# One product for both heads' softmax sums, taken in the batch's last tile, and one output projection for two batches

### What does this kernel compute?

```python
def _L0_xattn_ref(queries, keys, values, bias, w_out):
    q = _split_heads(queries, H); k = _split_heads(keys, H); v = _split_heads(values, H)
    logits = jnp.einsum('bhqd,bhkd->bhqk', q, k) + bias
    weights = jax.nn.softmax(logits * (1.0 / np.sqrt(hd)), axis=-1)
    attn = jnp.einsum('bhqk,bhkd->bhqd', weights, v)
    combined = attn.transpose(0, 2, 1, 3).reshape(B, Sq, H * hd)
    return combined @ w_out
...
x = x + jnp.tanh(g_xattn[0]) * _L0_xattn_ref(_layernorm(x, axis=-1), ctx_1024, ctx_1024, fside_1x16xSxS2_0, L0_xattn_w_out)
```

### What was edited?

A second column of ones stands beside each pair's values, so the product with the values gives the sums twice. The head masks keep one copy for each head, one plane then holds everything after the planes are added, and one product of `o_sum` replaces two of `o_mask`. It now needs `add_heads` first. `own_heads` moves from tile 5 to tile 4 on ScalarE, `add_heads` from tile 6 to tile 5 on GpSimd, ahead of `queries(b + 1, (3, 4))`, and `spread_sums` from the end of tile 5 to tile 6 on TensorE, after the first third. The projection and the update of the residual are made once for two batches, with 112 columns in place of 56.

```diff
-VS = PAIR + 1
+VS = PAIR + 2
...
-        r_inv = sb("r_inv", [P, 2, S])
+        r_inv = sb("r_inv", [P, 2, 2, S])
...
-        spread_sb = sb("spread_sb", [P, 2, P])
+        spread_sb = sb("spread_sb", [P, P])
...
+                    if b > 0 and t == 5:
+                        add_heads(b - 1)
                     if 0 < b < B - 1 and t == 5:
                         queries(b + 1, (3, 4))
...
-                    if b > 0 and t == 6:
-                        add_heads(b - 1)
...
-                    if b > 0 and t == 5:
+                    if b > 0 and t == 4:
                         own_heads(b - 1)
...
             def update(b):
-                dve.wait_ge(projected, b + 1)
-                if b == 0:
+                dve.wait_ge(projected, (b + 1) // 2)
+                if b == 1:
                     dve.wait_ge(gates_done, 1)
-                r = resid[:, S * b:S * (b + 1)]
-                dve.scalar_tensor_tensor(out=r, in0=ps_m[:, 0:S], scalar=gates[:, 0:1], in1=r,
+                r = resid[:, S * (b - 1):S * (b + 1)]
+                dve.scalar_tensor_tensor(out=r, in0=ps_m[:, 0:2 * S], scalar=gates[:, 0:1], in1=r,
                                          op0=ALU.mult, op1=ALU.add).then_inc(updated, 1)
...
-                        if b > 1 and t == 2 and j == 0:
+                        if b > 1 and b % 2 == 1 and t == 2 and j == 0:
                             update(b - 2)
...
             def spread_sums(b):
 
-                pe.wait_ge(masked, 2 * (b + 1))
-                for h in range(2):
-                    last = pe.matmul(r_acc, spread_sb[:, h, :], o_mask[:, h, :, :], start=h == 0, stop=h == 1)
-                last.then_inc(spread_rows, 1)
+                pe.wait_ge(summed, b + 1)
+                pe.matmul(r_acc, spread_sb[:, :], o_sum[:, :, :], start=True, stop=True).then_inc(spread_rows, 1)
...
                 for i in range(2):
-                    last = pe.matmul(ps_m[:, 0:S], wout_sb[:, i, :], r_inv[:, i, :], start=i == 0, stop=i == 1)
+                    last = pe.matmul(ps_m[:, 0:2 * S], wout_sb[:, i, :], r_inv[:, i, :, :], start=i == 0, stop=i == 1)
                 last.then_inc(projected, 1)
...
+                        if b > 0 and t == 6 and j == 0:
+                            spread_sums(b - 1)
...
-                    if b > 1 and t == 0:
+                    if b > 1 and b % 2 == 1 and t == 0:
                         project(b - 2)
...
-                    if b > 0 and t == 5:
-                        spread_sums(b - 1)
...
-            project(B - 2)
             spread_sums(B - 1)
```

More of the change, by code:

```diff
@@ L403, in ahead @@
             return b + d, (w + d) % RING, k + (w + d) // RING
-        NORM_IN = {1: (updated, (B - 3,) * (NQ - 1) + (B,)), 2: (mixed0, range(1, NQ + 1)), 3: (updated2, range(TC, TR + 1, TC))}
+        NORM_IN = {1: (updated, (B // 2 - 2,) * (NQ - 1) + (B // 2,)), 2: (mixed0, range(1, NQ + 1)), 3: (updated2, range(TC, TR + 1, TC))}
         def chunk(c):
@@ L1398, in _ @@
                 low(0, j)
-            pool.wait_ge(made, 7)
+            pool.wait_ge(made, 6)
             queries(0, (0, 1))
@@ L1562, in _ @@
             dve.memset(wout_sb[:, :, :], 0.0).then_inc(made, 1)
-            dve.memset(spread_sb[:, 1, :], 0.0).then_inc(made, 1)
             dve.wait_ge(ident_in, 16)
[L1566 to L1571, removed]
+            id_v = id_sb[:, :].rearrange("p (j i) -> p j i", j=4)
+            sum_rows = [id_v[:, :, PAIR + h:PAIR + h + 1] for h in range(2)]
+            spread_v = spread_sb[:, :].rearrange("p (j i) -> p j i", j=4)
+            dve.tensor_copy(spread_v, sum_rows[0].broadcast_to([P, 4, 32])).then_inc(made, 1)
+            dve.wait_ge(made, 2)
+            dve.tensor_copy(spread_v[:, :, HD:2 * HD], sum_rows[1].broadcast_to([P, 4, HD])).then_inc(made, 1)
+            dve.tensor_reduce(half_sb[:, :], id_sb[:, :].rearrange("p (j i) -> p i j", j=4)[:, PAIR:PAIR + 2, :],
+                              axis=AX.X, op=ALU.add).then_inc(made, 1)
             def per_token(v):
@@ L1615, in _ @@
             dve.tensor_copy(lead, rows_head[:, :, 0:WR].unsqueeze(2).broadcast_to([P, 2, TERMS, WR])).then_inc(led, 1)
-            dve.tensor_tensor(half_sb[:, :], diag4_sb[:, 0:2], diag4_sb[:, 2:3].broadcast_to([P, 2]), ALU.add).then_inc(made, 1)
+            dve.wait_ge(made, 4)
+            dve.tensor_tensor(half_sb[:, :], diag4_sb[:, 0:2], half_sb[:, :], ALU.add).then_inc(made, 1)
             low_queries(0)
@@ L1658, in invert @@
                 dve.wait_ge(spread_rows, b + 1)
-                dve.reciprocal(r_inv[:, :, :], r_acc).then_inc(inverted, 1)
+                dve.reciprocal(r_inv[:, :, b % 2, :], r_acc).then_inc(inverted, 1)
             def normalize(b):
@@ L1664, in normalize @@
                 dve.wait_ge(summed, b + 1)
-                dve.tensor_tensor(r_inv[:, :, :], o_sum[:, :, :], r_inv[:, :, :], ALU.mult).then_inc(combined, 1)
+                dve.tensor_tensor(r_inv[:, :, b % 2, :], o_sum[:, :, :], r_inv[:, :, b % 2, :], ALU.mult).then_inc(combined, 1)
             def update(b):
-                dve.wait_ge(projected, b + 1)
-                if b == 0:
+                dve.wait_ge(projected, (b + 1) // 2)
+                if b == 1:
                     dve.wait_ge(gates_done, 1)
-                r = resid[:, S * b:S * (b + 1)]
-                dve.scalar_tensor_tensor(out=r, in0=ps_m[:, 0:S], scalar=gates[:, 0:1], in1=r,
+                r = resid[:, S * (b - 1):S * (b + 1)]
+                dve.scalar_tensor_tensor(out=r, in0=ps_m[:, 0:2 * S], scalar=gates[:, 0:1], in1=r,
                                          op0=ALU.mult, op1=ALU.add).then_inc(updated, 1)
@@ L1695, in _ @@
             invert_std(dve, 1, 0, NQ - 1)
-            update(B - 2)
             invert(B - 1)
@@ L1720, in turn_q @@
                 if c == 2:
-                    pe.wait_ge(made, 7)
+                    pe.wait_ge(made, 6)
                 if c == 3:
@@ L1740, in keys @@
                     pe.wait_ge(kt_done, TH * b + j)
-                if j == 0 and b > 3:
-                    pe.wait_ge(updated, b - 3)
+                if j == 0 and b > 4:
+                    pe.wait_ge(updated, (b - 3) // 2)
                 for half in range(2):
```

### What did one profiled run look like?

The page is one execution under the profiler, slowest core; times in us unless marked ns, Lnnn a source line. Parts: engine busy times, 40 slices in busy tenths (PEclk is TensorE's granted clock), DMA queues, the critical chain, the costliest instruction groups (busy, mean ns, idle before and its releaser), DMA issues.

```text
span 1129.8 us, 33888 instructions
## 1 busy us (share of the span) xinstructions
PE 1072.0 (95%) x13294; PEld 875.5 (77%) x13294; DVE 782.3 (69%) x2178; ACT 774.7 (69%) x1389; POOL 650.3 (58%) x635
## 2 busy tenths in 40 slices
PE   4589999999999999999999999999899999899997
PEld 3478999999899998989989989795587787454553
DVE  6557777777777777777777777646566665687777
ACT  5457767677777776767777676545355555898996
POOL 3578888888888888888888887635511110000000
PEclk9989999999999999999999999999999999999999
DMA  8664444444545346345435534149179992232121
GB/s 229 209 187 118 138 144 121 130 148 130 121 134 156 108 130 169 99 130 161 120 116 158 135 103 132 43 151 199 48 172 215 215 200 50 51 66 57 35 67 24
DMA packets 167725, 144.62 MB, mean 128 GB/s; under 512 B 37472, under 2 KB 143376, under 8 KB 167568
## 3 DMA queue, kind: packets, MB, share of 16 engines
q1 hardware_dynamic: 166560, 137.09, 46.4%
q10 hardware_dynamic: 1008, 5.38, 1.5%
HBM read 76.28 MB, written 8.09 MB: 75 GB/s over the span
## 4 chain that ended last, share of the span: by engine, by line
PE 88%; SPq 3%; DVE 3%; issue 2%; POOL 2%; ACT 2%; DMA 1%; ACTq 0%; DVEq 0%
PE ps_t L1788 25%; PE ps_o L1803 15%; PE ps_s L1778 13%; PE ps_s L1079 4%; PE ps_o L1046 4%; PE ps_m L1746 3%; PE ps_s L992 3%; PE ps_t L753 3%; PE ps_t L1020 2%; PE ps_t L1094 2%; PE ps_m L1094 2%; PE ps_o L1094 2%; PE ps_m L1821 2%; SPq L385 1%; PE ps_t L1079 1%
## 5 line engine op out<-in xcount | busy, mean ns | idle before, releaser
L1645 DVE CUSTOM_DVE_ANT_0 sc<-ps_s,bias_sb 128x500 f32<-128x500 f32 x672 | 441.9, 674 | 194.8 <-PE ps_s L1778 190.7
L1521 ACT ACTIVATE ptT<-ps_t 125x512 f32<-125x512 f32 x672 | 380.7, 611 | 199.9 <-PE ps_t L1788 191.8
L1788 PEld LDWEIGHTS ps_t<-id_sb,sc 128*125 128x125 f32 x2688 | 401.6, 189 | 23.5 <-issue 0.6
L1387 POOL TENSOR_SCALAR sc<-sc,negmax 128x1500 f32<-128x1500 f32 x224 | 339.6, 1516 | 121.7 <-DVE negmax L1653 117.7
L1788 PE MATMUL ps_t<-id_sb,sc 128*125 128x128 f32 x2688 | 405.4, 273 | 0.0
L1778 PE MATMUL ps_s<-kst,qbd 120*128 120x500 f16 x672 | 257.8, 384 | 13.8 <-POOL qbd L1370 9.1
L1803 PE MATMUL ps_o<-ptT,vp 125*32 125x112 f32 x6144 | 173.7, 261 | 0.4 <-issue 0.4
L1803 PEld LDWEIGHTS ps_o<-ptT,vp 125*32 125x32 f32 x6144 | 143.2, 110 | 15.8 <-issue 0.8
L1370 POOL TENSOR_TENSOR qbd<-qs,window_sb 120x280 f16<-120x280 f16 x160 | 100.6, 655 | 7.0 <-DMA qs<-q_hl 7.0
L1189 DVE TENSOR_TENSOR kst<-kst 128x448 f16<-128x448 f32 x128 | 78.0, 622 | 35.6 <-ACT kst L1166 35.2
L1778 PEld LDWEIGHTS ps_s<-kst,qbd 120*128 120x128 f16 x672 | 67.3, 100 | 40.2 <-POOL qbd L1370 16.3
(11 more groups left out here) (232 smaller groups left out, 1425.1 us busy)
## 6 DMA issues: line engine op xcount, KB each, us to landing
kst<-kT SPq DMA_DIRECT2D x240, 118.1 KB
kst<-hl SPq DMA_DIRECT2D x240, 118.1 KB
kv<-in_ctx_dram SPq DMA_DIRECT2D x24, 672.0 KB
kvx<-in_ctx_dram SPq DMA_DIRECT2D x12, 672.0 KB
kst<-in_ctx_dram SPq DMA_DIRECT2D x12, 672.0 KB
sc<-w_rows SPq DMA_DIRECT2D x32, 224.0 KB, 3.4
k_kept<-kT SPq DMA_DIRECT2D x8, 756.0 KB, 5.1
ptT<-k_kept SPq DMA_DIRECT2D x8, 756.0 KB, 8.3
```

The costliest lines, as they stand in the source:

```text
L1387: pool.tensor_scalar(sc[:, s, :], sc[:, s, :], negmax[:, s:s + 1], 1.0, ALU.add, ALU.mult).then_inc(shifted, 1)
L1521: act.activation(turned(t, q), ps_t[0:KP, q, :].rearrange("p (c r) -> p c r", r=P), ACT.Exp).then_inc(probs, 1)
L1645: dve.tensor_tensor_reduce(out=sc[:, s, KT * j:KT * (j + 1)], in0=ps_s[:, j, 0:KT], in1=bias_sb[:, t, KT * j:KT * (j + 1)], scale=SCALE0, ...
L1788: last = pe.transpose(ps_t[0:KP, q, P * c:P * (c + 1)], sc[:, slot(n), KP * cc:KP * (cc + 1)], id_sb[:, :])
```

### How fast was the old version?

| what | value |
|---|---|
| median of 3 runs | 1131.61 us (1128.46 to 1136.24) |
| profiled execution | 1131.65 us, span 1129.8 us |
| PE busy | 1072.0 us (95%) |
| PEld busy | 875.5 us (77%) |
| DVE, ACT, POOL busy | 782.3, 774.7, 650.3 us |
| PEld L1778 idle, released by POOL qbd L1370 | 16.3 us, 31 times, longest 8.3 us |
| L1812 (spread) and L1821 (projection) | 128 passes each |

### Faster or slower?

New time over old: 1.0111, so slower.

The changed kernel takes 1144.8 us (median of 4 runs, 1143.07 to 1148.38), the kernel before 1131.19 us over its 4 runs: 13.6 us more, a ratio of 1.0111 with a 95% interval of 1.0083 to 1.0139 (9.4 to 15.7 us). TensorE has less to do and waits more.

What follows compares the result with a forecast made beforehand. The prediction took TensorE's wait for GpSimd's query write as the bound: 1131.6 us, +12 us for the later write in 30 batches, -1 us at the end, sum 1142.6 us; it predicted 1142.5 us, range 1136 to 1147 us.

Steps and rivals of the forecast that it cites:

- The size per batch: GpSimd's 0.42 us sum of the heads, moved ahead of the query write: about +0.40 us in each of 30 batches.
- the other terms of the loop: On TensorE from the next batch's first scores to tile 2's: spread +0.26 us and projection -0.26 us, which cancel.
- the moved spread: The spread's two remaining fp32 passes at their new place on TensorE, behind the wait: +0.26 us per batch.
- the shared projection: One projection on TensorE for two batches: gives back 0.26 us per batch in the mean.
- the class of over 1%: Outcome slower by over 1%, given a chance of 0.43; within 1% had 0.49, faster by over 1% 0.08.
- TensorE's saved passes ahead of the wait: Two spread passes saved before TensorE's weight load for the next scores, about 0.26 us: they only lengthen its wait.
- the 16 us: Spread and projection passes saved over 32 batches: about 16 us given back if TensorE alone were the limit.
- Works without a gap: GpSimd, idle 1.20 us before the shift at 509.97, then works gaplessly until the query write ends at 521.74.
- The tail's gain: Last batch, without a query write, keeps its savings and the tail loses one projection: about -1 us.
- the +12 us: About +0.40 us per batch from the later query write, over the 30 batches that prepare queries.
- the net of +11 us: Whole kernel: +12 us from the 30 batches and -1 us from the last batch and tail.

Runs made afterwards that it cites:

- a kernel with the same start-up code: The changed kernel with the sum of the heads put back behind the query write of the same tile, all else as changed: 1133.16 us, ratio 1.0006.

### Why was the prediction right, and where its terms were off?

**The main cause: GpSimd's 0.42 us sum stands ahead of a write that TensorE waits for.** The kernel took 13.6 us more, 1144.8 against 1131.19 us. Before the change TensorE's weight load for the next batch's first scores waited 0.21 us in each batch for GpSimd to write the queries into `qbd`. The change put GpSimd's sum of the two head planes ahead of this write, since the new spread product needs the sum early. The write came 0.39 us later and every batch took 0.39 us more (21.79 to 22.18 us in the mean), about 11 us in 30 batches; the wait became 1.08 us, as the spread products that stood ahead of it had gone too. Put the sum back behind the write, with all else as changed, and the kernel took 1133.16 us beside 1130.81 us of before, a difference within the scatter: the loss is gone. The spread products followed 0.34 us after the end of the sum and did not wait for it there, so the sum need not have stood ahead of the write at all. Put only the sum ahead of the write in the kernel before, together with ScalarE's head masks one tile earlier but with none of the new arithmetic, and it took 1144.1 us beside the same 1130.81 us: the loss is there.

**The size per batch was right.** I had read +0.40 to 0.42 us per batch, and expected the other terms of the loop to cancel. The order alone gave 0.39 us (21.79 to 22.18 us per batch), and the changed kernel with the sum behind the write kept a mean of 21.79 us, so the other terms do cancel. Both were priced a little too high, at 0.26 us: the moved spread costs 0.21 us (its first product to the next product of scores), and the shared projection gives back 0.22 us. The forecast of 1142.5 us was 2.3 us short of 1144.8 us. That is within the interval of the difference (9.4 to 15.7 us), and the profiled execution had lost 2.45 us before the first sum that stands ahead of a write, which a kernel with the same start-up code did not lose. The slowdown of 1.11% fell in the class of over 1%, to which I had given 0.43, less than the 0.49 for within 1%.

**That TensorE's saved passes ahead of the wait only lengthen it: right.** TensorE's busy time fell by 13.9 us while its wait for the write grew by 25.9 us (16.3 to 42.2 us). With the sum back behind the write, the wait was still 0.70 us in place of 0.21: the 0.49 us of spread products saved ahead of it had turned into waiting. Passes behind the wait do count, as the next point shows. With the query write moved to tile 4 in both kernels, the kernel before took 1126.84 us and the changed one 1112.04 us, 14.8 us apart, near the 16 us that I had given as the worth of the passes if TensorE alone were the limit.

**The shared projection's gain was a little too large in the prediction.** I had it as 0.26 us per batch in the mean, two fp32 projections made once. Alone in the kernel before it brought 5.8 us (1125.04 beside 1130.81 us), 0.22 us per batch: a batch without a projection took 21.30 us, but one with it 21.84 us, 0.05 us more than the 21.79 us of before. TensorE's timeline has both parts. With 56 columns the projection holds up the next product by 0.49 us, which a batch without it saves, and with 112 columns by 0.54 us. I had taken 0.52 us from the weight loads, whose durations overlap the next product and are the same for both widths. VectorE's update of the residual also grew, from 0.27 to 0.33 us, but it stands ahead of the maximum of tile 2, and GpSimd still waited for the later maximum of tile 5, so the growth does not reach the loop.

**"Works without a gap" was not exact.** I had GpSimd busy from its shift of tile 2 (the subtraction of the row maximum) to the query write. In the kernel before, the copy of the values ends at 518.86 us (517.38 + 1.48) and the shift of tile 5 starts at 519.00, and with only the order changed the trace names this gap: 0.15 us for VectorE's maximum. So the loop enters GpSimd at the shift of tile 5, not of tile 2. The sum stands behind that shift either way, and its price is the same.

**The tail's gain did not show.** The prediction took 1 us off for one projection fewer at the end and a last batch that keeps its savings. From the last query write to the end of the span it was 409.5 us before and 409.7 us after, one trace each; why nothing came of it is open. On the other side the +12 us were about 11.0 us in the trace. So the net of +11 us that I forecast agrees with the 11.2 us that the trace shows for batches and tail, but in part by luck, as one miss made up for the other.

**Busy shares pointed the other way.** GpSimd was busy for 58% of the span and TensorE for 95%, yet 0.42 us of GpSimd's order cost 0.39 us per batch, and the 0.49 us of TensorE's passes ahead of the wait gave nothing back. The Trainium skill, Perfetto Trace Analysis, section Identifying the Most-Contended Engine, takes the engine with the highest occupancy as the one to optimize first, and judges TensorE's headroom by the busy share of its weight loads, 77% here and still the highest. By that rule the passes should have paid; here those behind the wait did, and those ahead of it only with the query write out of the way. Its next section, Optimization Strategy, tells to find the gaps on that engine and what releases them: the trace agrees, as TensorE's gap of 0.21 us, released by GpSimd's `qbd`, was what decided. The batch's only other gap with a named producer, 0.17 us by VectorE's maximum, is as long as three that have none.

### What carries over to other kernels?

A small regular wait of the busiest engine, here 0.21 us in a batch of 21.8 us, can be the sign of a loop that runs over several engines. Here each waited for the next: TensorE 0.21 us for GpSimd's write, GpSimd 0.14 us for VectorE's maximum, VectorE 1.17 us for TensorE's scores. In such a loop work added ahead of the producer cost nearly its full length (0.39 of 0.42 us), work taken from the busiest engine ahead of the wait gave nothing, and work taken behind the wait paid. Before moving an operation earlier on a lightly loaded engine, look at what stands behind it there and who waits for that. When a saving doesn't show, try to move the gating write: with the write a tile earlier in both kernels, the same arithmetic gave 14.8 us.

### What did the runs show that I had not expected?

- The columns of an fp32 product were nearly free at this size. One projection with 56 columns held up TensorE's next product by 0.49 us, one with 112 columns by 0.54 us, so sharing it by two batches nearly halved its cost. The weight loads alone, 0.52 us for both widths, do not show the difference.
- The chain that ended last turned from 88% TensorE and 2% GpSimd to 52% and 30% for 0.39 us more of GpSimd's work per batch. The shares of that view before the change did not show that GpSimd was on the loop; the wait rows did.
- The place where the loop enters GpSimd stayed the same. With the projection shared, GpSimd stands idle before the shift of tile 5 for about 0.2 us in batches without a projection and for under 0.1 us in those with one, which looks as if the maximum mattered only in the first kind. But with the query write in tile 5, that shift started 0.10 us after the end of VectorE's maximum in both kinds, and in the kernel before as well.
